# Threshold search of a sparse feed-forward layer: one row on 64 partitions, or two halves of it on 128

## The chip, the cores and the metric

One Trainium2 chip, one core. The time is the device time of one execution in microseconds. Five engines work in parallel and meet through semaphores: TensorE (matmuls and transposes; PE in the profile), VectorE (DVE), ScalarE (ACT), GpSimd (POOL), and SyncE (SP), which issues the loads here.

## What is computed

A perceiver of two layers on x of 2 x 32 x 512 with a context of 2 x 512 x 512, all float32: layer norm and cross attention (32 heads, 8 of keys and values, 128 wide), a sparse feed-forward block, a small gated block, then cross attention with normed queries and keys, causal self attention, and a block with ternary weights. The change is in the sparse feed-forward block:

```python
s = jax.nn.silu(jnp.einsum('bsh,ih->bsi', x, w_gate))      # 64 rows of I = 1376
_, idx = jax.lax.top_k(-jnp.abs(s), int(0.5 * I))          # the 688 smallest of each row
s = s.at[rows, idx].set(0.0)
s = s * jnp.einsum('bsh,ih->bsi', x, w_up)
return jnp.einsum('bsi,hi->bsh', s, w_down)
```

Of equal magnitudes those with the lower index are dropped first.

## The kernel before

T = 64 rows (2 x 32), I1 = 1376 columns, HALF = 688, CW = 344, P = 128, IT = 11 column tiles, KDROP = 688. All engines run programs written out by hand that meet through semaphores. `bank_plan` fixes one order in which the three PSUM banks bankA are used; each use is a named piece of work (a tile of keys, of values, a transposed weight tile). `fills["search"]` is the list of such pieces that TensorE works through while VectorE searches: key and value tiles of layer 1 (line 520) and transposes of the tiles of w_down, w12 and w3 (`weight_tile`, lines 612 and 614). SP loads those weights in `stage_order` into eight buffers (line 398), each when the tile eight before it has been transposed; ACT copies the transposed tiles out (line 922).

The gate matmuls (line 780) put columns 0 to 687 of the 64 rows on partitions 0 to 63 of bankS and columns 688 to 1375 on partitions 64 to 127; the up matmuls do so in bankTO. ACT takes the Silu of each half (line 1064), writing both to `gs` on partitions 0 to 63, so that a row lies on one partition, and then the magnitudes (`mag`, line 1067) and the up values (line 1070). POOL multiplies up by gs (line 1161). POOL also makes the low parts of split weights in this stretch (line 1129, 128 x 1024).

VectorE looks for the exact threshold of each row, the 688th smallest magnitude, by bisection over its bits. Upper 16 bits: a mask (line 1409), then 15 steps of three dependent instructions: count what is below `cand` with an accumulator (line 1414), compare the count with KDROP (line 1415), update `cand` (line 1416). Between the loops a count, `need`, and three passes that keep the lower 16 bits of the ties (lines 1420 to 1425). Lower bits: 16 steps of the same form (lines 1428 to 1430), with `need` as a pointer for the bound. `link` puts a semaphore wait behind each instruction. After the loops (lines 1433 to 1446) the threshold is put together, two comparison passes, a running sum of the ties (scan, line 1443), their selection, and the product with up, which releases TensorE.

TensorE then transposes the result in 11 tiles (line 791), VectorE copies them to sT (lines 1451 to 1455), and 11 matmuls with dT (line 800, two instructions each) fill the two halves of bankW, which VectorE adds to the residual (lines 1221, 1222). Layer norms and the rest follow in a chain. Most of layer 1 is the unit of cross attention: scores, exponential, line 1314 for the division, transposes, outputs.

Of the kernel before, what the change touches and what calls it, by code (L numbers as in the profile page):

```python
# [25 lines left out]
BF16 = mybir.dt.bfloat16  # L26
U32 = mybir.dt.uint32
U16 = mybir.dt.uint16
# [4 lines left out]
P = 128  # L33
# [11 lines left out]
CW = HALF // 2  # L45
AKV, AD = 8, 16
# [34 lines left out]
def bank_plan():  # L81
# [47 lines left out]
    w_tiles = [(n, t) for n, c in (("wd", IT), ("w12", 8), ("w3", 4)) for t in range(c)]  # L129
# [26 lines left out]
def perceiver(nc, cst, at, x, ctx_4096, L0_xattn_Wq, L0_xattn_bq, L0_xattn_Wkv, L0_xattn_bkv, L0_xattn_Wo,  # L156
# [7 lines left out]
    with ExitStack() as stack:  # L164
# [60 lines left out]
        dT = late[:, 0:IT * D].rearrange("p (t n) -> p t n", t=IT)  # L225
# [17 lines left out]
        gs, up, mag = [work[0:T, i * I1:(i + 1) * I1] for i in range(3)]  # L243
        junk = work[0:T, 3 * I1:3 * I1 + HALF].bitcast(BF16)
        sT = bitw[:, :, :].rearrange("p a n -> p (a n)")[:, 0:IT * T].rearrange("p (t n) -> p t n", t=IT)

        hi16, lo16 = [bitw[0:T, :, :].rearrange("p a n -> p (a n)").bitcast(U16)[:, i * I1:(i + 1) * I1]
# [83 lines left out]
        def tile_rows(t):  # L331
            return min(P, I1 - t * P)


# [12 lines left out]
        def _(sp):  # L347
# [36 lines left out]
            def load_stage(n):  # L384
# [5 lines left out]
                if kind == "wd":  # L390
                    r = tile_rows(t)
                    dst = dst.rearrange("p (a n) -> p a n", a=4)[:, :, 0:r]
                    src = L0_attn_w_down[:, t * P:t * P + r].rearrange("(a p) n -> p a n", p=P)
# [29 lines left out]
            for n in stage_order[2 * IT + STG:3 * IT + STG]:  # L423
                load_stage(n)
            load_kv((1, 2))
            for n in stage_order[3 * IT + STG:]:
                load_stage(n)
# [23 lines left out]
        def _(pe):  # L451
# [151 lines left out]
            def weight_tile(name):  # L603
# [4 lines left out]
                r = P if kind in ("w12", "w3") else tile_rows(t)  # L608
# [178 lines left out]
            for n, ts in enumerate((range(8), range(8, IT))):  # L787
                a = take(("sT", n))
                for t in ts:
                    r = tile_rows(t)  # L790
# [4 lines left out]
            emptied(pe, ("wd", IT - 2))  # L795
            emptied(pe, ("wd", IT - 1))
# [121 lines left out]
        def _(act):  # L918
# [31 lines left out]
            def general(name):  # L950
# [40 lines left out]
                elif kind == "wd":  # L991
                    r = tile_rows(name[1])
                    copy(name, dT[0:r, name[1], :], a[0:r, :])
# [69 lines left out]
            for h in range(2):  # L1063
# [532 lines left out]
```

## Time and profile before

| | |
|---|---|
| runs | 496.02, 498.12, 497.71 us, median 497.71 |
| span of the profiled execution, first to last instruction | 494.6 us |
| busy: PE, DVE, ACT, POOL | 441.7, 233.4, 175.3, 78.9 us |
| chain that ended last: PE, DVE, DMA | 67%, 22%, 4% of the span |
| of it lines 1428, 1414, 1416 | 5%, 5%, 2% |
| mean granted clock of TensorE | 0.958 of full |

The profiled execution's own time is not given apart from its span; the three runs are others. The median is 3.1 us above the span, which leaves out what lies around the first and the last instruction. A row of a timeline gives start and duration in microseconds, engine, line, operation, output and input, and in brackets how long the engine was idle before it and what ended that. A row of the groups gives the number of instructions behind an x, then their busy time in us and the mean of one in ns, then the idle time before them in us.

### The profile page before, as it was taken

The numbers are of one execution on the slowest core, as the hardware profiler recorded it, in microseconds if no ns is written. First come the engines' busy times: TensorE is split into PE (matmuls) and PEld (weight loads), VectorE is DVE, ScalarE is ACT, GpSimd is POOL, SyncE is SP. The second block draws the span as 40 slices with busy tenths as digits, with TensorE's granted clock in tenths as the row PEclk, the third lists the DMA queues.
The fourth block names the chain that finished last, engine by engine and source line by source line (L and its number), as shares of the span: only waits on it lengthen the run. The fifth ranks groups of instructions, "written<-read, shape, count | busy, mean of one in ns | idle before, by whom it ended". The sixth has DMA issues, their size and how long they took to land.

```text
span 494.6 us, 7397 instructions
## 1 busy us (share of the span) xinstructions
PE 441.7 (89%) x2856; PEld 331.2 (67%) x2856; DVE 233.4 (47%) x496; ACT 175.3 (35%) x517; POOL 78.9 (16%) x89
## 2 busy tenths in 40 slices
PE   6999999999999799999991039999999999999984
PEld 5596894795796676799990016577656866865652
DVE  4213232233133442899999962133542443643555
ACT  3312412322322434557672002136436326343020
POOL 4311011011012002214032001030133004000001
PEclk9999999999999899999997558999999999999998
DMA  8953302900930983045306000595646513040000
GB/s 302 365 204 114 142 1 85 342 2 1 313 112 5 340 250 119 3 122 154 125 6 235 14 2 0 172 357 195 234 121 225 188 52 119 2 170 1 0 1 11
DMA packets 40290, 64.37 MB, mean 130 GB/s; under 512 B 2398, under 2 KB 20990, under 8 KB 40256
## 3 DMA queue, kind: packets, MB, share of 16 engines
q1 hardware_dynamic: 39776, 63.64, 37.4%
q8 instruction: 23, 0.38, 0.3%
q10 hardware_dynamic: 224, 0.23, 0.2%
q14 instruction: 11, 0.09, 0.1%
q0 software_dynamic: 256, 0.04, 0.0%
HBM read 63.77 MB, written 0.13 MB: 129 GB/s over the span
## 4 chain that ended last, share of the span: by engine, by line
PE 67%; DVE 22%; DMA 4%; ACT 2%; issue 2%; SPq 1%; POOL 1%; POOLq 0%; DVEq 0%
PE bankA L520 28%; PE bankTO L697 6%; PE bankW L714 6%; DVE work L1428 5%; PE bankA L500 5%; DVE work L1414 5%; PE bankS L668 5%; PE bankTO L677 3%; DMA wq_sb<-in_L_attn_w_gate 2%; DMA wq_sb<-in_L_xattn_Wq 2%; DVE small L1416 2%; PE bankW L800 2%; PE bankA L614 2%; PE bankA L565 1%; PE bankTO L701 1%
## 5 line engine op out<-in xcount | busy, mean ns | idle before, releaser
L520 PE MATMUL bankA<-wv_hi,ctx_hi 128*128 128x256 f32 x256 | 74.7, 292 | 0.0
L520 PE MATMUL bankA<-wv_hi,ctx_lo 128*128 128x256 f32 x256 | 72.4, 283 | 0.0
L520 PE MATMUL bankA<-wv_lo,ctx_hi 128*128 128x256 f32 x256 | 72.4, 283 | 0.0
L520 PEld LDWEIGHTS bankA<-wv_hi,ctx_hi 128*128 128x128 f32 x256 | 49.0, 192 | 3.1 <-issue 2.6
L520 PEld LDWEIGHTS bankA<-wv_lo,ctx_hi 128*128 128x128 f32 x256 | 49.1, 192 | 0.6 <-issue 0.5
L520 PEld LDWEIGHTS bankA<-wv_hi,ctx_lo 128*128 128x128 f32 x256 | 49.0, 192 | 0.0
L946 ACT ACTIVATE knat<-bankA 128x128 f32<-128x128 f32 x64 | 16.9, 288 | 66.6 <-PE bankA L520 66.6
L1202 DVE COPY kv<-bankA 128x512 f32<-128x512 f32 (+1 forms) x22 | 14.8, 678 | 50.7 <-PE bankA L520 45.6
L520 PE MATMUL bankA<-wk_hi,ctx_hi 128*128 128x256 f32 x128 | 37.1, 290 | 0.0
L697 PE MATMUL bankTO<-work,kv 128*128 128x128 f32 x256 | 35.7, 283 | 1.0 <-ACT work L1018 0.8
L520 PE MATMUL bankA<-wk_lo,ctx_hi 128*128 128x256 f32 x128 | 36.2, 283 | 0.0
L520 PE MATMUL bankA<-wk_hi,ctx_lo 128*128 128x256 f32 x128 | 36.2, 283 | 0.0
L1129 POOL TENSOR_TENSOR wk_lo<-wk_in,wk_hi 128x1024 fp32r<-128x1024 f32 x8 | 19.0, 2374 | 104.5 <-ACT wk_hi L933 104.5
L697 PEld LDWEIGHTS bankTO<-work,kv 128*128 128x128 f32 x256 | 32.0, 195 | 4.9 <-issue 2.8
L1006 ACT ACTIVATE work<-bankS,small 128x512 f32<-128x512 f32 x32 | 21.9, 686 | 31.8 <-DVE small L1304 22.1
L668 PE MATMUL bankS<-kv,work 128*128 128x512 f32 x64 | 31.8, 599 | 0.0
L1018 ACT ACTIVATE work<-bankTO 128x512 f32<-128x512 f32 x32 | 19.1, 597 | 34.8 <-PE bankTO L677 34.6
L922 ACT ACTIVATE kv<-bankA 128x512 f32<-128x512 f32 (+1 forms) x39 | 22.7, 599 | 23.4 <-PE bankA L520 12.1
L500 PE MATMUL bankA<-wq_sb,xT 128*64 128x512 f32 x128 | 29.8, 599 | 1.1 <-issue 0.6
L714 PE MATMUL bankW<-wo_sb,work 128*64 128x512 f32 x128 | 29.7, 600 | 0.0
L791 PE MATMUL bankA<-csts,work 64*128 64x64 f32 (+1 forms) x11 | 1.4, 316 | 30.0 <-DVE work L1446 30.0
L520 PE MATMUL bankA<-ctx_hi,wk_hi 128*128 128x512 f32 x64 | 28.0, 437 | 0.0
(229 smaller groups left out, 868.0 us busy)
## 6 DMA issues: line engine op xcount, KB each, us to landing
wo_sb<-in_L_xattn_Wo SPq DMA_DIRECT2D x8, 2048.0 KB, 9.0
wq_sb<-in_L_xattn_Wq SPq DMA_DIRECT2D x7, 2048.0 KB, 8.8
wk_in<-in_L_xattn_Wk SPq DMA_DIRECT2D x8, 512.0 KB, 7.3
wv_in<-in_L_xattn_Wv SPq DMA_DIRECT2D x8, 512.0 KB, 8.2
wq_sb<-in_L_ffn_w SPq DMA_DIRECT2D x12, 256.0 KB, 3.6
wq_sb<-in_L_attn_w_gate SPq DMA_DIRECT2D x10, 256.0 KB, 5.4
wq_sb<-in_L_attn_w_up SPq DMA_DIRECT2D x10, 256.0 KB, 6.1
wq_sb<-in_L_attn_w_down SPq DMA_DIRECT2D x10, 256.0 KB, 4.1
```

Source lines behind the costliest of these rows:

```text
L500: mm = pe.matmul(a[h * T:(h + 1) * T, :], xT[:, k, :], wq_sb[:, k, h * 512:(h + 1) * 512], start=(k == 0), stop=(k == KT - 1))
L520: mm = pe.matmul(dst, st(a, k), mv(b, k), start=(k == 0 and n == 0), stop=(k == KT - 1 and n == 2))
L668: mm = pe.matmul(bankS[:, n % 2, :], q, kT_of(slot)[:, j, b, 0:S], start=True, stop=True)
L697: mm = pe.matmul(o, v_of(slot)[:, 4 * b + k, c], PT[:, n % 2, k, :], start=(k == 0), stop=(k == 3 and not layer))
L714: mm = pe.matmul(bankW[half * T:(half + 1) * T, :], oT[:, h, :], wo_sb[:, h, :], start=first, stop=last)
L922: act.activation(dst, src, ACT.Copy).then_inc(empties(name), 1)
L946: q = act.activation(dst[0:rows, h * HD:(h + 1) * HD], bank(name)[0:rows, h * HD:(h + 1) * HD], ACT.Square, accum_out=sm(64 + 4 * (m % 4) ...
L1006: e = act.activation(Pr[:, r, 0:S], bankS[:, r, :], ACT.Exp, bias=sm(8 * r), accum_out=sm(8 * r + 1))
L1018: act.activation(PT[:, r, :, :], bankT.rearrange("p (k g) -> p k g", k=4), ACT.Copy)\
L1129: pool.tensor_tensor(lo[:, :, :], src[:, :, :], hi[:, :, :].bitcast(F32), ALU.subtract)\
L1414: link(dve.tensor_scalar(junk, hi16, cand, 0.0, ALU.is_lt, ALU.add, accum_out=cnt))
L1428: link(dve.tensor_scalar(junk, lo16, low, 0.0, ALU.is_gt, ALU.add, accum_out=cnt))
```

## The change

The row stays split as the matmuls leave it: `gs`, `up`, `mag`, `junk`, `hi16` and `lo16` become 128 x 688, with columns 0 to 687 of a row on partition r and the others on partition 64 + r. Silu, up copy, masks, counts, scan and products each run once over 128 partitions. A count is then a partial one, so each step copies the counts of the upper half to the lower and of the lower to the upper (`other_half`, two copies of 64 x 1) and the comparison adds both before it compares. The next candidate without the correction (`after`) is made by an instruction with no wait in front of it. After the scan the lower half's number of ties is taken from the upper half's quota. The transposes become 6 of 128 x 128 (NJ = 6), and since each column tile of a half has its own rows of w_down, there are ND = 12 tiles of w_down instead of 11, the twelfth in `bitw[:, 2, :]`, and 12 matmuls.

```diff
+NJ = -(-HALF // P)
+ND = 2 * NJ
...
-        gs, up, mag = [work[0:T, i * I1:(i + 1) * I1] for i in range(3)]
-        junk = work[0:T, 3 * I1:3 * I1 + HALF].bitcast(BF16)
+        gs, up, mag = [work[:, i * HALF:(i + 1) * HALF] for i in range(3)]
+        junk = work[:, 3 * HALF:3 * HALF + CW].bitcast(BF16)
...
-            for n, ts in enumerate((range(8), range(8, IT))):
+            for n, js in enumerate((range(4), range(4, NJ))):
                 a = take(("sT", n))
-                for t in ts:
-                    r = tile_rows(t)
-                    mm = pe.transpose(a[0:r, (t % 8) * T:(t % 8 + 1) * T], gs[:, t * P:t * P + r], ident[0:T, 0:T])
+                for j in js:
+                    r = half_rows(j)
+                    mm = pe.transpose(a[0:r, (j % 4) * P:(j % 4 + 1) * P], gs[:, j * P:j * P + r], ident)
                 mm.then_inc(a_full, 1)
...
-            for t in range(IT):
-                r, half = tile_rows(t), t % 2
-                mm = pe.matmul(bankW[half * T:(half + 1) * T, :], sT[0:r, t, :], dT[0:r, t, :],
-                               start=(t < 2), stop=(t >= IT - 2))
+            for j in range(NJ):
+                r = half_rows(j)
+                for h in range(2):
+                    mm = pe.matmul(bankW[h * T:(h + 1) * T, :], sT[0:r, j, h * T:(h + 1) * T], dT(2 * j + h)[0:r, :],
+                                   start=(j == 0), stop=(j == NJ - 1))
...
-            for h in range(2):
-                act.activation(gs[:, h * HALF:(h + 1) * HALF].rearrange("p (c n) -> p c n", c=2),
-                               bankS[h * T:(h + 1) * T, :, 0:CW], ACT.Silu).then_inc(silu_done, 1)
-            act.wait_ge(silu_done, 2)
+            act.activation(gs.rearrange("p (c n) -> p c n", c=2), bankS[:, :, 0:CW], ACT.Silu).then_inc(silu_done, 1)
+            act.wait_ge(silu_done, 1)
...
+            def other_half(src):
+
+                link(dve.tensor_copy(other[0:T, :], src[T:P, :]))
+                link(dve.tensor_copy(other[T:P, :], src[0:T, :]))
...
+            def narrow(what, bound, op, goal, step, up):
+
+                ins = dve.tensor_scalar(junk, what, bound, 0.0, op, ALU.add, accum_out=cnt)
+                ins.then_inc(dve_chain, 1)
+                chain[0] += 1
+                nxt = step / 2 if step > 1.0 else 0.0
+                link(dve.tensor_scalar(after, bound, -up * nxt, None, ALU.add))
+                other_half(cnt)
+                link(dve.tensor_scalar(flip, cnt, other, goal, ALU.add, ALU.is_ge))
+                link(dve.scalar_tensor_tensor(out=bound, in0=flip, scalar=up * step, in1=after,
+                                              op0=ALU.mult, op1=ALU.add))
...
             for bit in range(14, -1, -1):
-
-                step, after = float(1 << bit), float(1 << (bit - 1)) if bit else 0.0
-                link(dve.tensor_scalar(junk, hi16, cand, 0.0, ALU.is_lt, ALU.add, accum_out=cnt))
-                link(dve.tensor_scalar(flip, cnt, float(KDROP), step, ALU.is_ge, ALU.mult))
-                link(dve.scalar_tensor_tensor(out=cand, in0=cand, scalar=after, in1=flip,
-                                              op0=ALU.add, op1=ALU.subtract))
+                narrow(hi16, cand, ALU.is_lt, float(KDROP), float(1 << bit), -1.0)
...
             for bit in range(15, -1, -1):
...
+                narrow(lo16, low, ALU.is_gt, need, float(1 << bit), 1.0)
...
+            link(dve.tensor_copy(other[T:P, :], mag[0:T, HALF - 1:HALF]))
+            link(dve.tensor_tensor(tie[T:P, :], tie[T:P, :], other[T:P, :], ALU.subtract))
             link(dve.scalar_tensor_tensor(out=mag, in0=mag, scalar=tie, in1=gs, op0=ALU.is_gt, op1=ALU.mult))
```

The counts before `need` and `tie` get `other_half` and a sum as well.

## Rows read from the trace of the kernel before

**Rows 1.** TensorE's timeline, 291 to 302 us: start, duration, instruction, idle before.

```profile
291.06 1.43 PE L791 MATMUL bankA<-csts,work 64*128 64x64 f32 x11 [29.99 <-DVE work L1446]
293.46 8.31 PE L800 MATMUL bankW<-late,bitw 128*64 128x512 f32 x22 [0.96 <-DVE bitw L1451]
```

**Rows 2.** Busy time by engine in TensorE's gap; its columns:

```profile
core 0: us, PE busy (x) PEld busy (x) DVE busy (x) ACT busy (x) POOL busy (x), PEclk, DMA share, GB/s
262.00:291.00 29.00, 0.00 (x0) 0.00 (x0) 27.81 (x44) 2.33 (x7) 3.54 (x3) 0.56 0.21 78
```

**Rows 3.** VectorE's timeline: first step, first passes after the loops' starts.

```profile
200.50 1.64 DVE L1414 TENSOR_SCALAR_CACHE_REDUCE work<-bitw,small 64x1376 bf16<-64x1376 uint16 x1
202.07 0.08 DVE L1414 DVE_READ_ACCUMULATOR work<-bitw,small 64x1 f32 x1
202.18 0.14 DVE L1415 TENSOR_SCALAR small<-small 64x1 f32<-64x1 f32 x1
202.36 0.15 DVE L1416 SCALAR_TENSOR_TENSOR small<-small 64x1 f32<-64x1 f32 x1
202.55 1.64 DVE L1414 TENSOR_SCALAR_CACHE_REDUCE work<-bitw,small 64x1376 bf16<-64x1376 uint16 x1
...
242.40 1.64 DVE L1428 TENSOR_SCALAR_CACHE_REDUCE work<-bitw,small 64x1376 bf16<-64x1376 uint16 x1
...
278.73 1.64 DVE L1433 TENSOR_SCALAR_CACHE_REDUCE work<-bitw,small 64x1376 bf16<-64x1376 uint16 x1
```

**Rows 4.** VectorE's groups by shape: count, busy us, mean ns, idle before.

```profile
L1245 DVE COPY work<-bankA 32x256 f32<-32x256 f32 x8 | 3.4, 422 | 1.5 <-POOL small L1117 1.3
...
L1429 DVE TENSOR_SCALAR small<-small 64x1 f32<-64x1 f32 x16 | 3.3, 205 | 0.6
...
L1557 DVE TENSOR_SCALAR kv<-xn,small 64x512 f32<-64x512 f32 x1 | 0.5, 538 | 0.0
```

**Rows 5.** VectorE's groups by shape: the update of the first loop.

```profile
L1416 DVE SCALAR_TENSOR_TENSOR small<-small 64x1 f32<-64x1 f32 x15 | 9.1, 605 | 0.5
```

**Rows 6.** POOL's timeline, its long runs from 203 to 269 us.

```profile
204.22 3.17 POOL L1161 TENSOR_TENSOR work<-work 64x1376 f32<-64x1376 f32 x1 [8.81 <-ACT work L1070]
...
223.56 2.37 POOL L1129 TENSOR_TENSOR wk_lo<-wk_in,wk_hi 128x1024 fp32r<-128x1024 f32 x1 [2.20 <-ACT wk_hi L933]
...
229.42 2.40 POOL L1129 TENSOR_TENSOR wv_lo<-wv_in,wv_hi 128x1024 fp32r<-128x1024 f32 x1 [3.49 <-ACT wv_hi L933]
...
254.43 2.37 POOL L1129 TENSOR_TENSOR wk_lo<-wk_in,wk_hi 128x1024 fp32r<-128x1024 f32 x1 [2.20 <-ACT wk_hi L933]
...
265.81 2.34 POOL L1129 TENSOR_TENSOR wv_lo<-wv_in,wv_hi 128x1024 fp32r<-128x1024 f32 x1 [2.19 <-ACT wv_hi L933]
```

**Rows 7.** VectorE's timeline in a POOL run.

```profile
229.71 0.14 DVE L1415 TENSOR_SCALAR small<-small 64x1 f32<-64x1 f32 x1
229.88 1.95 DVE L1416 SCALAR_TENSOR_TENSOR small<-small 64x1 f32<-64x1 f32 x1
```

**Rows 8.** VectorE's groups by shape: passes at several rates and sizes.

```profile
L1443 DVE TENSOR_TENSOR_SCAN work<-work 64x1376 f32<-64x1376 f32 x1 | 3.0, 3018 | 0.0
...
L1235 DVE TENSOR_TENSOR work<-bankA,small 128x512 f32<-128x512 f32 x4 | 2.8, 691 | 18.7 <-POOL small L1117 18.7
...
L1445 DVE TENSOR_TENSOR work<-work 64x1376 f32<-64x1376 f32 x1 | 1.6, 1582 | 0.0
...
L1441 DVE TENSOR_SCALAR work<-work,small 64x1376 f32<-64x1376 f32 x1 | 0.9, 929 | 0.0
```

**Rows 9.** ScalarE's groups by shape, 190 to 206 us: the Silu.

```profile
L1064 ACT ACTIVATE work<-bankS 64x688 f32<-64x688 f32 x2 | 1.5, 739 | 0.1
```

**Rows 10.** VectorE's timeline: two instructions with no wait between them.

```profile
483.32 0.14 DVE L1208 TENSOR_SCALAR small<-small 64x1 f32<-64x1 f32 x1
483.39 0.47 DVE L1548 TENSOR_SCALAR kv<-xres,small 64x512 f32<-64x512 f32 x1
```

**Rows 11.** Timelines of POOL and VectorE in layer 0.

```profile
116.35 2.36 POOL L1129 TENSOR_TENSOR wv_lo<-wv_in,wv_hi 128x1024 fp32r<-128x1024 f32 x1 [6.71 <-ACT wv_hi L933]
...
117.77 1.23 DVE L1314 TENSOR_SCALAR work<-work,small 128x512 f32<-128x512 f32 x1
```

More of the change, by code:

```diff
@@ L128, in bank_plan @@
     c2 = c2[:7] + [c2[8], c2[7]] + c2[9:]
-    w_tiles = [(n, t) for n, c in (("wd", IT), ("w12", 8), ("w3", 4)) for t in range(c)]
+    w_tiles = [(n, t) for n, c in (("wd", ND), ("w12", 8), ("w3", 4)) for t in range(c)]
     search, n = [], 0
@@ L224, in perceiver, with dT @@
         uT = late[:, 0:KT * I1].rearrange("p (k i) -> p k i", k=KT)
-        dT = late[:, 0:IT * D].rearrange("p (t n) -> p t n", t=IT)
+        def dT(t):
+            return late[:, t * D:(t + 1) * D] if t < IT else bitw[:, 2, :]
         w3T = late[:, IT * D:(IT + 4) * D].rearrange("p (k n) -> p k n", k=KT)
@@ L332, in tile_rows, with half_rows @@
             return min(P, I1 - t * P)
+        def half_rows(j):
+            return min(P, HALF - j * P)
         splits = [(0, p) for p in range(NP)] + [(1, p) for p in range(NP)]
@@ L422, in _ @@
             load_kv((1, 1))
-            for n in stage_order[2 * IT + STG:3 * IT + STG]:
+            for n in stage_order[2 * IT + STG:2 * IT + ND + STG]:
                 load_stage(n)
             load_kv((1, 2))
-            for n in stage_order[3 * IT + STG:]:
+            for n in stage_order[2 * IT + ND + STG:]:
                 load_stage(n)
@@ L607, in weight_tile @@
                 pe.wait_ge(d_st[i % STG], 16 * (i // STG + 1))
-                r = P if kind in ("w12", "w3") else tile_rows(t)
+                r = P if kind in ("w12", "w3") else half_rows(t // 2) if kind == "wd" else tile_rows(t)
                 a = take(name)
@@ L991, in general @@
                 elif kind == "wd":
-                    r = tile_rows(name[1])
-                    copy(name, dT[0:r, name[1], :], a[0:r, :])
+                    r = half_rows(name[1] // 2)
+                    copy(name, dT(name[1])[0:r, :], a[0:r, :])
                 elif kind in ("w12", "w3"):
@@ L1405, in _, with count @@
             hi_half, lo_half = [gs.bitcast(U16).rearrange("p (n two) -> p n two", two=2)[:, :, i] for i in (1, 0)]
-            cand, cnt, flip, tie = sm(100, 1, T), sm(101, 1, T), sm(102, 1, T), sm(103, 1, T)
-            low, need = sm(104, 1, T), sm(105, 1, T)
-            dve.wait_ge(silu_done, 2)
+            cand, cnt, flip, tie, low, need, other, after = [sm(100 + i) for i in range(8)]
+            def other_half(src):
+                link(dve.tensor_copy(other[0:T, :], src[T:P, :]))
+                link(dve.tensor_copy(other[T:P, :], src[0:T, :]))
+            def count(what, bound, op):
+                link(dve.tensor_scalar(junk, what, bound, 0.0, op, ALU.add, accum_out=cnt))
+            def narrow(what, bound, op, goal, step, up):
[8 more added lines that the diff above has]
+                                              op0=ALU.mult, op1=ALU.add))
+            dve.wait_ge(silu_done, 1)
             link(dve.tensor_scalar(hi16, hi_half, 0x7FFF, None, ALU.bitwise_and))
@@ L1426, in _ @@
             for bit in range(15, -1, -1):
-                step, after = float(1 << bit), float(1 << (bit - 1)) if bit else 0.0
-                link(dve.tensor_scalar(junk, lo16, low, 0.0, ALU.is_gt, ALU.add, accum_out=cnt))
-                link(dve.tensor_scalar(flip, cnt, need, step, ALU.is_ge, ALU.mult))
-                link(dve.scalar_tensor_tensor(out=low, in0=low, scalar=after, in1=flip,
-                                              op0=ALU.subtract, op1=ALU.add))
-            link(dve.tensor_scalar(junk, lo16, low, 0.0, ALU.is_gt, ALU.add, accum_out=cnt))
-            link(dve.tensor_tensor(tie, need, cnt, ALU.subtract))
+                narrow(lo16, low, ALU.is_gt, need, float(1 << bit), 1.0)
+            count(lo16, low, ALU.is_gt)
+            other_half(cnt)
+            link(dve.tensor_tensor(tie, cnt, other, ALU.add))
+            link(dve.tensor_tensor(tie, need, tie, ALU.subtract))
             link(dve.tensor_scalar(flip.bitcast(U32), cand, 65536.0, None, ALU.mult))
```

40 lines of the change are left out of this document (20 added, 20 removed).

## The prediction

> **What bounds the kernel now.** I read the page's chain first (in the table above): mostly TensorE, and a fifth VectorE, where the search runs. TensorE's timeline says where that share lies: before the transposes of line 791 TensorE waits 29.99 us for the product of line 1446 [rows 1]. So the filler matmuls put beside the search end at 291.06 - 29.99 = 261.1 us and the search goes on to 291.0. In that hole nothing runs on TensorE and its granted clock is 0.56 of full on average [rows 2]. Whatever shortens the VectorE chain from the Silu to line 1446 is worth its full length, until 30 us are gone.
>
> How is that chain built? The first step of the search [rows 3]: the counting pass starts at 200.50, its accumulator is read from 202.07, line 1415 follows at 202.18, line 1416 at 202.36, and the next pass starts at 202.55. The period is 2.05 us, 1.64 of them in the pass. Each small instruction costs about 0.15 us and 0.03 behind its semaphore, so 0.18. In the second loop the small comparison has a pointer for its bound and takes 0.205 [rows 4], period 2.11. There are 15 and 16 steps.
>
> The sums of these, 30.8 and 33.8 us, are less than the loops last. The rest are **holds**. Line 1416 has a mean of 605 ns [rows 5] where its instance in the step took 0.15: 15 x 0.45 = 6.75 us. The second loop lasts from the pass at 242.40 to that at 278.73 [rows 3], 36.3, so 2.5 are held. POOL's timeline shows who holds: POOL's product of line 1161 and four subtractions of line 1129 [rows 6]. Line 1415 at 229.71 runs in 0.14 in the middle of the POOL run that began at 229.42, but line 1416, with two tensors to read, starts at 229.88 and lasts 1.95, to POOL's end at 231.82 [rows 7]. The counting passes, with one tensor each, I take as not held: with 1.64 for each of them and the holds of line 1416 the first loop comes out at 200.5 + 30.8 + 6.75 = 238.05.
>
> **The change, part by part.** Rate: a product of 1376 columns takes 1.582 and one of 512 columns 0.691, although the latter runs on 128 partitions and the former on 64 [rows 8]. So a column costs 1.03 ns whatever the number of partitions, and 688 columns fewer save 0.71 us, once for each one-rate pass. The doubled-rate ones (line 1441, 929 ns [rows 8]) save half, 0.35.
>
> 1. *ACT, before the search.* Two Silus of 64x688 at 0.739 [rows 9] become one of 128x688: 0.75 saved, all on the path. First mask (line 1409) at double rate: 0.35. The first count starts at 199.4 instead of 200.5. Line 1070 also becomes one copy; it waits for its matmuls, so POOL's product starts one such copy, 0.75, sooner than 204.22 and lasts half of 3.17.
>
> 2. *A step.* Removed: 0.71 of the pass. Added: the instruction that makes `after`, two copies between the halves; the comparison gains a pointer (`other`), the update stays. `after` has no wait in front of it. Such a pair is in the trace: an instruction that starts at 483.32 and takes 0.14, and the next already at 483.39 [rows 10]. So `after` starts 0.07 behind the accumulator's read, and costs 0.14 instead of 0.18. The copies are not in the trace. From below a copy of one element can't be under the 0.145 of line 1415. Line 1245 copies 256 columns between partition halves in 0.422 [rows 4], less 256 x 1.03 ns leaves 0.158, which is the upper end by this row: crossing halves costs nothing seen here. I take 0.15 and a gap, 0.18 each. The comparison with one pointer takes 0.205 (0.24 with the gap). With two pointers, in the second loop, line 1557 has 0.538 for 512 columns at double rate [rows 4], less 0.265 leaves 0.27 (0.305 with the gap). The update is 0.19. Counted from the start of the pass: read of the accumulator 0.86, `after` 0.93, copies 1.11 and 1.29, comparison 1.47, update at 1.71 or 1.775, next pass at 1.90 or 1.965. A step gives back only 0.15. Loops: 15 x 0.15 + 16 x 0.145 = 4.6 us.
>
> The Trainium skill, "VectorE: DVE Perf Modes", section on the errata of SBUF-source operations, speaks against this edit: every instruction pays a fixed latency, so tiles should be 512 elements or more. The trace agrees in kind (0.145 for one element); this rule is why 0.71 saved leaves 0.15.
>
> 3. *Between the loops.* Before 4.35 us, from that 238.05 to 242.40 [rows 3]. Saved: 0.71 on the count; the three passes over 16-bit data (lines 1422 to 1424) have no row here and save between nothing and 0.71 each; I take 0.35, 0.18 and 0.35, since line 1441 with wider data has the double rate. Added: two copies and a sum, 0.54. Net 1.05, 3.3 left.
>
> 4. *After the loops,* 12.3 us before, from 278.73 [rows 3] to 291.06 [rows 1]. Saved: count 0.71, lines 1441 and 1442 0.35 each, the scan 1.43 (3018 ns is twice 1.03 for each column and 0.15, so two columns' time for one [rows 8]), lines 1444 to 1446 0.71 each. Added: two copies, a sum, then the carry's copy and its subtraction, 0.91. Net 4.1, 8.2 left.
>
> 5. *Holds.* With the steps above I place the updates against POOL's runs [rows 6], taken as fixed, since TensorE and ACT set them. Updates stand at 201.1 + 1.90k. The third comes at 204.9, just as POOL's shortened product ends: 0.1 (before 2.8). The thirteenth at 223.9 is held to 225.96, 1.9. The fifteenth, at 229.60, falls 0.18 inside the run of 229.42 and is held to 231.85, 2.1. First loop over at 231.9. Second loop from 235.2, updates at 237.0 + 1.965k: the tenth at 254.66, again just inside, held to 256.83, 2.0. The last run comes 0.45 later than 265.81, because a twelfth down tile stands in front of it (four transposes of 128 columns; the eleven of 64 took 1.43 at the low clock [rows 1], so four of twice the width at the full one about 0.5); it ends near 268.6 and holds the fifteenth update from 266.7, 1.8. Second loop over at 270.6. Holds 7.9 instead of 9.3.
>
> 6. *The end.* 270.6 + 8.2 = 278.8 for the last product, 12.2 us sooner. TensorE's filler with its extra tile ends at 261.6, so it still waits 17 us: the tile is hidden by this wait, and would cost 0.45 if the wait were gone. Its load, on SP's queue, its copy on ACT and its buffer (a free third of bitw) are hidden in the same hole. Behind the product: six transposes of 128 columns instead of eleven of 64, even; the copies of sT 0.06 more; and twelve matmul pairs instead of eleven. The 22 took 8.31, 0.38 each with the clock low for most of it [rows 1, 2]; two more cost 0.4 (if the clock is up by then) to 0.8, I take 0.5. Net 12.2 - 0.55 = 11.65. From there on each load and matmul is started by what precedes it in the same chain, so the rest slides forward as it is.
>
> The profiled span of 494.6 becomes 482.95. The median shown is 3.1 above that span; I carry it over: 497.7 - 11.65 = **486.0**, -2.3%.
>
> **The rivals.**
> - *A. The holds slip* (faster). Two updates stand only 0.2 inside a POOL run. If the step is 0.02 shorter, both start before it; the first loop then ends at 229.6, and the sum between the loops is held 0.9 instead, the second loop ends with the last run, at 268.65. Gain 1.95 more: 484.1. Against: it takes both margins. Chance 0.22.
> - *B. The copies are held too.* Line 1314, which has one tensor but runs at double rate, starts at 117.77 in a POOL run that ends at 118.71 and takes 1.23: held [rows 11]. Line 1415, one element, was not [rows 7]. Placed as in 5, holds on the copies end the second loop 0.85 later: 486.9. The Trainium skill, same page, section on two Vector instructions with no wait between them, says that an instruction in a two-port mode reads through an interface shared with GpSimd, and its tier table has a float copy in that mode; by that rule it is this rival. Chance 0.10.
> - *C. The exchange costs more than the pass saves* (slower). Place: the two copies of each step, each dependent on the last, in a form that no row shows. A gain of 11.65 over 31 steps is 0.376 a step, so from 0.19 more on each copy it decides; at 0.45 for a copy (about that of line 1245 with all its columns) 31 x 0.54 = 16.7 is lost: 502.8. The fixed part of that row speaks against it. Chance 0.05.
> - *D. The gain is stopped downstream,* at a load that keeps its time while the chain moves up. The weights for layer 1 are asked for by 268.6 and used after 291, so 12 us fit; against it stands also that every later load is released by the chain. It would give about 495 to 497. Chance 0.04.
>
> **How the numbers follow.** My forecast has 0.59, with 485 to 488.5 as its own range (the two extra matmuls, 0.02 a step, the clock's return, the 2 us between runs shown). A 0.22, B 0.10, C 0.05, D 0.04. The range of 8 in 10 reaches down to A with a step that is also 0.03 shorter, 482.5, and up to copies that cost 0.05 more each (3 us), 489.5. A difference of 0.5% (2.5 us) is about what can be told from none here. Faster by more: 0.59 + 0.22 + 0.10 = 0.91. Same: 0.04 of D and 0.01 of C. Slower: 0.04.
>
> **What would show it.** The pass at 0.92 us on 128x688; copies at 0.15; the update's start to start 1.90 and 1.965 where not held; the sum of holds 6 to 8; the wait in front of line 791's successor at 17 us; product to product -12.2. If a copy reads over 0.3, or the wait is above 25, I was wrong in part 2; if the wait is 17 and the span has not moved by 11, D.

## The result and the profile after

The changed kernel takes 481.25 us (479.57 to 482.68, 4 runs) against 497.56 (496.02 to 498.12, 4 runs): ratio 0.968, 95% interval [0.965, 0.971], so 16.3 us less. The forecast was 486.0 in a range of 482.5 to 489.5; the sign was right, the gain was larger than it allowed. Its profiled execution has a span of 478.8 us and took 480.63. In every run here whose span and time are both known they lie about 1.8 us apart. By that the profiled execution before (span 494.6) took about 496.4 (an estimate), and some 1.3 of the 3.1 us up to the median are not time around the first and the last instruction: that execution was faster than the median.

Three stretches split the span. From the start to the first mask: 199.48 us before, 199.30 after. From the first mask (line 1409, now 1435) to the end of the last product (line 1446, now 1470): 91.5 and 75.9. From there to the end: 203.6 and 203.6. All but 0.2 us of the gain is in the second.

TensorE's timeline of the changed kernel, in the form of [rows 1]:

```profile
275.30 1.54 PE L799 MATMUL bankA<-csts,work 128*128 128x128 f32 x6 [13.16 <-DVE work L1470]
```

TensorE waits 13.2 us instead of 30.0. Its filler work, with the twelfth down tile, ends at 262.1, and the last product at 275.2. The first step of the changed search, VectorE's timeline, beside [rows 3]:

```profile
199.98 0.93 DVE L1424 TENSOR_SCALAR_CACHE_REDUCE work<-bitw,small 128x688 bf16<-128x688 uint16 x1
200.83 0.08 DVE L1424 DVE_READ_ACCUMULATOR work<-bitw,small 128x1 f32 x1
200.83 0.15 DVE L1428 TENSOR_SCALAR small<-small 128x1 f32<-128x1 f32 x1
201.01 0.15 DVE L1415 COPY small<-small 64x1 f32<-64x1 f32 x1
201.20 0.15 DVE L1416 COPY small<-small 64x1 f32<-64x1 f32 x1
201.38 0.21 DVE L1430 TENSOR_SCALAR small<-small 128x1 f32<-128x1 f32 x1
201.63 0.16 DVE L1431 SCALAR_TENSOR_TENSOR small<-small 128x1 f32<-128x1 f32 x1
201.82 0.93 DVE L1424 TENSOR_SCALAR_CACHE_REDUCE work<-bitw,small 128x688 bf16<-128x688 uint16 x1
```

The pass of 688 columns on 128 partitions is 0.93, and the two copies 0.15 each, one behind the other every 0.18 to 0.19. What I had not forecast stands in the second and third line: the read of the accumulator and the instruction that makes `after` start at the same 200.83. The first copy follows at 1.03 after the pass's start, not 1.11, and the period is 1.845 instead of 1.90 (1.91 instead of 1.965 in the second loop).

VectorE's groups from 198 to 276 us, for sizes and mean durations (compare [rows 8]):

```profile
L1424 DVE TENSOR_SCALAR_CACHE_REDUCE work<-bitw,small 128x688 bf16<-128x688 uint16 x31 | 28.8, 929 | 1.1
...
L1415 DVE COPY small<-small 64x1 f32<-64x1 f32 x33 | 4.9, 149 | 1.1
...
L1470 DVE TENSOR_TENSOR work<-work 128x688 f32<-128x688 f32 x1 | 0.9, 874 | 0.0
...
L1464 DVE TENSOR_TENSOR_SCAN work<-work 128x688 f32<-128x688 f32 x1 | 1.6, 1592 | 0.0
```

The halves behave by the rates that [rows 8] give: scan 3018 to 1592 ns, product 1582 to 874. What is left to read are the holds. VectorE's timeline, all instances that were held, one copy that ran beside POOL (225.27), and three updates that a POOL run did not meet (224.04, 228.21, 254.66):

```profile
205.32 0.41 DVE L1431 SCALAR_TENSOR_TENSOR small<-small 128x1 f32<-128x1 f32 x1
...
224.04 0.16 DVE L1431 SCALAR_TENSOR_TENSOR small<-small 128x1 f32<-128x1 f32 x1
...
225.27 0.15 DVE L1415 COPY small<-small 64x1 f32<-64x1 f32 x1
...
225.89 0.64 DVE L1431 SCALAR_TENSOR_TENSOR small<-small 128x1 f32<-128x1 f32 x1
...
228.21 0.16 DVE L1431 SCALAR_TENSOR_TENSOR small<-small 128x1 f32<-128x1 f32 x1
...
230.13 2.59 DVE L1445 TENSOR_SCALAR bitw<-work 128x688 uint16<-128x688 uint16 x1
...
254.66 0.16 DVE L1431 SCALAR_TENSOR_TENSOR small<-small 128x1 f32<-128x1 f32 x1
...
256.56 0.83 DVE L1431 SCALAR_TENSOR_TENSOR small<-small 128x1 f32<-128x1 f32 x1
...
267.16 2.07 DVE L1459 TENSOR_TENSOR small<-small 128x1 uint32<-128x1 uint32 x1
```

POOL's timeline, its five long runs (compare [rows 6]):

```profile
204.03 1.69 POOL L1166 TENSOR_TENSOR work<-work 128x688 f32<-128x688 f32 x1 [8.05 <-ACT work L1076]
...
224.14 2.37 POOL L1134 TENSOR_TENSOR wk_lo<-wk_in,wk_hi 128x1024 fp32r<-128x1024 f32 x1 [2.20 <-ACT wk_hi L942]
...
229.95 2.40 POOL L1134 TENSOR_TENSOR wv_lo<-wv_in,wv_hi 128x1024 fp32r<-128x1024 f32 x1 [3.44 <-ACT wv_hi L942]
...
255.00 2.37 POOL L1134 TENSOR_TENSOR wk_lo<-wk_in,wk_hi 128x1024 fp32r<-128x1024 f32 x1 [2.20 <-ACT wk_hi L942]
...
266.88 2.34 POOL L1134 TENSOR_TENSOR wv_lo<-wv_in,wv_hi 128x1024 fp32r<-128x1024 f32 x1 [2.19 <-ACT wv_hi L942]
```

Read together: the update at 205.32 waits for the end of the run of 204.03, and so on. Over their own durations the five lose 0.25, 0.48, 2.07, 0.67 and 1.91, together 5.4 us, where the kernel before lost 9.4. Two of the five are no longer updates. Line 1445 is a mask over 688 columns with one tensor, which waits for the run's end at 232.35 and then works through its columns, and line 1459 is a sum of two one-column tensors behind the second loop. The copy at 225.27 ran in 0.15 in the middle of a POOL run.

### The profile page after: what moved, and what is told of

Read it like the earlier page. It is cut to its first block, busy times and chain, and to the rows that moved or that the text cites. A ratio compares the mean times of both kernels' runs of the same rounds, so it can differ in the third digit from the quotient of the medians.

```text
span 478.8 us, 7501 instructions
## 1 busy us (share of the span) xinstructions
PE 440.9 (92%) x2857; PEld 329.4 (69%) x2857; DVE 215.6 (45%) x597; ACT 173.6 (36%) x516; POOL 77.7 (16%) x89
## 4 chain that ended last, share of the span: by engine, by line
PE 69%; DVE 19%; DMA 4%; issue 2%; ACT 2%; SPq 1%; POOL 1%; POOLq 0%; DVEq 0%
PE bankA L528 29%; PE bankTO L705 6%; DVE work L1424 6%; PE bankW L722 6%; PE bankA L508 5%; PE bankS L676 5%; PE bankTO L685 3%; DMA wq_sb<-in_L_xattn_Wq 2%; DMA wq_sb<-in_L_attn_w_gate 2%; PE bankW L809 2%; DVE small L1430 2%; PE bankA L622 1%; PE bankA L573 1%; DVE small L1431 1%; PE bankTO L709 1%
## 5 line engine op out<-in xcount | busy, mean ns | idle before, releaser
L1424 DVE TENSOR_SCALAR_CACHE_REDUCE work<-bitw,small 128x688 bf16<-128x688 uint16 x31 | 28.8, 929 | 1.1
```

The costliest lines, as they stand in the source:

```text
L1424: ins = dve.tensor_scalar(junk, what, bound, 0.0, op, ALU.add, accum_out=cnt)
```

## The experiments

Lengths below are from the start of the first mask to the end of the last product: the entry into the search differs by up to 3.3 us between profiled executions of kernels with the same program up to there (197.5 to 200.9), and a whole span mixes that in. Of the kernel before the length is 91.5, of the changed one 75.9.

**The change without the holds.** Two kernels, before and changed, with the five POOL runs cut to one column. Left out are most of the up product and of the low parts of two weight splits; the search sees the same data.

```diff
-                    pool.tensor_tensor(lo[:, :, :], src[:, :, :], hi[:, :, :].bitcast(F32), ALU.subtract)\
+                    w = 1 if (layer, p) in ((1, 1), (1, 2)) else 2 * HD
+                    pool.tensor_tensor(lo[:, :, 0:w], src[:, :, 0:w], hi[:, :, 0:w].bitcast(F32), ALU.subtract)\
                         .then_inc(lo_done, 1)
...
-            pool.tensor_tensor(up, up, gs, ALU.mult).then_inc(gu_done, 1)
+            pool.tensor_tensor(up[:, 0:1], up[:, 0:1], gs[:, 0:1], ALU.mult).then_inc(gu_done, 1)
```

> Changed kernel with the five long POOL runs of the search stretch cut to one column each (the product of line 1166 and the four subtractions of line 1134), so most of the up product and of the low parts of two splits are left out. Theory (holds): no update, mask or sum on VectorE is held any more; the 5.4 us of holds go, the last product (line 1470) ends at 269.9 instead of 275.2 and the span falls by 5.4 us to 473.4. Rival (the long instances have another cause, such as the fetch of instructions): the update keeps instances of 0.4 to 2 us and the span stays within 1 us of 478.8.

> Kernel before with the same five POOL runs cut to one column, the same work left out. Theory (holds): 9.4 us of holds go, line 1416 has a mean of 155 ns instead of 605, the last product ends at 281.6 instead of 291.0, span 485.2. Against q_after the change is then worth 281.6 - 269.9 + 0.6 (the changed kernel enters the search 0.6 us later) = 12.3 us in the chain, which is its work alone; the other 3.9 us of the 16.3 are luck with the holds. Rival (the change gains by its work alone): the difference of the two quiet kernels stays at 15 to 16 us.

Measured lengths: 82.16 for the kernel before and 70.60 for the changed one; with their POOL runs 91.52 and 75.94. So the holds are 9.4 and 5.3 us, as expected. The expected spans (473.4 and 485.2) were missed, at 471.3 and 484.4, by the entry and by what follows the search. The groups of the update, first of the kernel before, then of the changed one, both without the runs:

```profile
L1417 DVE SCALAR_TENSOR_TENSOR small<-small 64x1 f32<-64x1 f32 x15 | 2.3, 152 | 0.5
```

```profile
L1432 DVE SCALAR_TENSOR_TENSOR small<-small 128x1 f32<-128x1 f32 x31 | 4.9, 160 | 1.1
```

The mean of line 1416 in [rows 5] was 605 ns. Without the runs it is 152 (line 1417 of that kernel), and the long instances are gone, so the rival of another cause fell. The expectation of 12.3 us for the work of the change alone comes out as 82.16 - 70.60 = 11.56, and 0.75 for the Silu that lies ahead of the mask. The rest of the 15.6 us in this length, 4.0, is the holds. Of spans this comparison would have said 484.4 - 471.3 = 13.1, since the entry was 2.2 us sooner in one of them, where the Silu explains only 0.75.

**What the missing wait is worth.** On the quiet changed kernel:

```diff
-                ins = dve.tensor_scalar(junk, what, bound, 0.0, op, ALU.add, accum_out=cnt)
-                ins.then_inc(dve_chain, 1)
-                chain[0] += 1
+                link(dve.tensor_scalar(junk, what, bound, 0.0, op, ALU.add, accum_out=cnt))
```

> q_after with a wait between the count and the instruction that makes `after`. Theory: `after` starts together with the read of the accumulator when it has no wait (both at 200.83), 0.08 to 0.12 us earlier than behind a wait; with the wait a step takes 1.93 to 1.96 instead of 1.845, 31 steps 2.6 to 3.6 us more, the last product at 272.4 to 273.4. Rival (a wait costs nothing on one engine): the step stays at 1.85.

VectorE's timeline, one step: pass, read, `after`, next pass.

```profile
200.20 0.93 DVE L1425 TENSOR_SCALAR_CACHE_REDUCE work<-bitw,small 128x688 bf16<-128x688 uint16 x1
...
201.06 0.08 DVE L1425 DVE_READ_ACCUMULATOR work<-bitw,small 128x1 f32 x1
...
201.18 0.15 DVE L1427 TENSOR_SCALAR small<-small 128x1 f32<-128x1 f32 x1
...
202.17 0.93 DVE L1425 TENSOR_SCALAR_CACHE_REDUCE work<-bitw,small 128x688 bf16<-128x688 uint16 x1
```

`after` now starts 0.12 behind the read instead of together with it; the period is 1.97, the length 74.38, 3.8 us more or 0.122 a step, a little over what I expected. So a wait on the own engine's semaphore is not free where the instruction in front is a pass with an accumulator.

**The price of the exchange.** On the quiet changed kernel, the copies in the steps left out; the comparison adds the own partial count twice, so the thresholds are others:

```diff
-                other_half(cnt)
-                link(dve.tensor_scalar(flip, cnt, other, goal, ALU.add, ALU.is_ge))
+                link(dve.tensor_scalar(flip, cnt, cnt, goal, ALU.add, ALU.is_ge))
```

> q_after without the exchange in the steps: no copies, the comparison adds the own partial count twice, so the thresholds differ from the reference's. Theory: 31 x 2 copies at 0.183 from start to start go, a step takes 1.48 and 1.54, the last product ends 11.3 us sooner than in q_after. Rival (the copies across halves hide part of what follows, or the instruction behind them pays for them): less than 9 or more than 13 us.

Length 59.3, 11.3 less than 70.6. The exchange costs 0.365 a step, two instructions with nothing hidden in them. This kernel also shows the other side of the wait: the last product ends at 258.5, before the filler, and TensorE does not wait for it at all but transposes 3.4 us later, when the filler is through. Its timeline, transposes and down matmuls:

```profile
261.91 0.82 PE L799 MATMUL bankA<-csts,work 128*128 128x128 f32 x6
263.85 5.08 PE L809 MATMUL bankW<-late,bitw 128*64 128x512 f32 x21 [1.12 <-DVE bitw L1475]
```

The transposes take 0.82 instead of 1.54 and the first 21 down matmuls 5.08 instead of 7.75, at a granted clock of 1.00.

**Two copies that don't depend on each other.** On the changed kernel:

```diff
-                link(dve.tensor_copy(other[0:T, :], src[T:P, :]))
+                dve.tensor_copy(other[0:T, :], src[T:P, :]).then_inc(dve_chain, 1)
+                chain[0] += 1
                 link(dve.tensor_copy(other[T:P, :], src[0:T, :]))
```

> Changed kernel with no wait between the two copies of an exchange (they don't depend on each other). If the second copy starts as early behind the first as `after` does behind its neighbour, a step falls by 0.08 us to 1.77 and 1.83. If it is held until the first has ended, because it reads and writes other partitions than the first (which the Trainium skill, VectorE: DVE Perf Modes, section on two Vector instructions with no wait between them, says), a step falls by 0.03 at most. In both cases the last product moves by less than 0.5 us, as the last POOL run pins it; what the steps save becomes hold (5.3 to 7.9 us).

VectorE's timeline, both copies:

```profile
201.75 0.15 DVE L1415 COPY small<-small 64x1 f32<-64x1 f32 x1
201.93 0.15 DVE L1417 COPY small<-small 64x1 f32<-64x1 f32 x1
```

The second copy starts 0.18 behind the first, as with the wait; the period stays 1.845, the length 75.95. The second of the two possibilities holds: these two copies, which start in different partitions, don't overlap. The Trainium skill, page VectorE: DVE Perf Modes, section on two Vector instructions with no wait between them, has a rule for this: an instruction whose input or output starts in another group of 32 partitions than the last one's starts only when all earlier ones have ended. By that rule the second copy is held and `after`, which starts on partition 0 as the pass and the read do, is not; the trace agrees in both places (0.18 behind the first copy, 0.00 behind the read). That the partitions are the reason is not shown by a run: none has two such copies on the same partitions without a wait.

**A delay in front of the search.** 20 memsets of one column before the first loop:

```diff
+            for _ in range(20):
+                link(dve.memset(cand, float(1 << 14)))
```

> Changed kernel with 20 dependent memsets of one column put in front of the first loop, 0.1 us each, so 2.0 us more work on the path. Theory (POOL's runs gate the search): placing the steps of 1.845 and 1.91 against the five POOL runs, the last run, which held line 1459 for 1.9 us, takes up most of the delay: from the first mask to the last product 75.9 + 0.8 = 76.7 us, with 4.2 us of holds instead of 5.3. Rival (the path is a plain sum): 77.9.

Measured length 78.25, near the rival's 77.9 and far from 76.7: the forecast of this run failed. But the trace shows that the delay itself was mispriced. VectorE's timeline: the 20 memsets, the first pass, and two of the instances that were held.

```profile
200.36 2.44 DVE L1438 MEMSET small<- 128x1 f32 x20
...
202.83 0.93 DVE L1424 TENSOR_SCALAR_CACHE_REDUCE work<-bitw,small 128x688 bf16<-128x688 uint16 x1
...
230.41 2.30 DVE L1431 SCALAR_TENSOR_TENSOR small<-small 128x1 f32<-128x1 f32 x1
...
269.03 0.56 DVE L1431 SCALAR_TENSOR_TENSOR small<-small 128x1 f32<-128x1 f32 x1
```

The first pass starts 3.18 after the mask, where it was 0.68: the delay is 2.5 us, not 2.0. An estimate with 2.5, the instruction times of `q_after` placed against this run's POOL runs, gives holds of 1.43, 0.49, 2.14, 0.72 and 0.38 and a length of 78.26. The trace has 1.43 at 204.48, 0.49 at 226.23, 2.14 at 230.41, 0.74 at 256.85 and 0.40 at 269.03. So the single holds bear out how updates and POOL's runs meet, after the fact and not as forecast. The length alone would not: a plain sum with 2.5 gives 78.4. The holds don't absorb a delay as a rule: this one cost 2.3 of its 2.5.

**The kernel before, with an update that POOL doesn't hold.** Two lines, nothing else:

```diff
-                link(dve.scalar_tensor_tensor(out=cand, in0=cand, scalar=after, in1=flip,
-                                              op0=ALU.add, op1=ALU.subtract))
+                link(dve.tensor_scalar(cand, cand, after, flip, ALU.add, ALU.subtract))
...
-                link(dve.scalar_tensor_tensor(out=low, in0=low, scalar=after, in1=flip,
-                                              op0=ALU.subtract, op1=ALU.add))
+                link(dve.tensor_scalar(low, low, after, flip, ALU.subtract, ALU.add))
```

> Kernel before with the update of both loops written as a TENSOR_SCALAR (the candidate is the only tensor, the correction a pointer) instead of a SCALAR_TENSOR_TENSOR with two tensors; same values. Theory: a small instruction with one tensor is not held by POOL, so the five holds (9.4 us) vanish from the updates, while each of 31 updates costs 0.06 more for its pointer (0.15 to 0.21): the last product 7.5 us sooner, 490.0 us, half of the change's gain without the change. Rival (any pointer or small instruction is held alike): the mean of the update stays above 0.5 us and the time at 497 to 499.

VectorE's timeline, an update in the middle of a POOL run (222.45 to 224.82), and groups:

```profile
224.38 0.20 DVE L1416 TENSOR_SCALAR small<-small 64x1 f32<-64x1 f32 x1
...
L1416 DVE TENSOR_SCALAR small<-small 64x1 f32<-64x1 f32 x15 | 3.1, 205 | 0.5
...
L1428 DVE TENSOR_SCALAR small<-small 64x1 f32<-64x1 f32 x16 | 3.3, 205 | 0.6
```

No update lasts over 0.21, though the runs of POOL are as before. A counting pass that starts at 222.52, inside the same POOL run, takes its 1.64 too. Length 83.8, 7.7 less, as expected. Time 488.55 (486.40 to 490.82) against 496.74, ratio 0.983 [0.979, 0.987]. The gain is clear of the noise, though it may be under 2%, and half of the change's gain comes from the choice of an opcode.

**POOL's last run out of the way.** On the changed kernel:

```diff
+            pool.wait_ge(s_done, 1)
             split_lo(1, 2, "V")
```

> Changed kernel with POOL's last long run (the low part of the value weights of pair 2) put behind the last product, while TensorE transposes; same values. Theory: the hold of 1.9 us on line 1459 goes, the last product comes 1.9 us sooner and nothing waits for the run, which is needed only behind the 7.7 us of down matmuls: 479.3 us. Rival (the run now delays what follows): as the changed kernel or above, 481.3 to 483.

POOL's run and the sum that it had held (POOL's timeline, then VectorE's):

```profile
272.07 2.35 POOL L1134 TENSOR_TENSOR wv_lo<-wv_in,wv_hi 128x1024 fp32r<-128x1024 f32 x1 [8.72 <-DVE work L1471]
...
265.82 0.16 DVE L1460 TENSOR_TENSOR small<-small 128x1 uint32<-128x1 uint32 x1
```

Length 74.03, 1.9 less, as expected. The time is 477.76 (476.63 to 478.28), ratio to the kernel before 0.962 [0.959, 0.964]; I expected 479.3. Of the 1.5 us beyond that, the kernel before was 0.8 lower in this round (496.74 instead of 497.56), and the stretch behind the last product was 0.7 shorter in the profiled execution (10.0 us to the first addition instead of 10.8), which lies within its variation.

**Both, another step, and the clock.** `fold` on top of that rewrites the step so that no update reads two tensors and `after` goes:

```diff
-                link(dve.tensor_scalar(after, bound, -up * nxt, None, ALU.add))
-                other_half(cnt)
-                link(dve.tensor_scalar(flip, cnt, other, goal, ALU.add, ALU.is_ge))
-                link(dve.scalar_tensor_tensor(out=bound, in0=flip, scalar=up * step, in1=after,
-                                              op0=ALU.mult, op1=ALU.add))
+                for a, b in ((slice(0, T), slice(T, P)), (slice(T, P), slice(0, T))):
+                    g = goal if isinstance(goal, float) else goal[b, :]
+                    link(dve.tensor_scalar(other[a, :], cnt[b, :], -1.0, g, ALU.mult, ALU.add))
+                link(dve.tensor_scalar(flip, cnt, other, step, ALU.is_ge, ALU.mult))
+                if up < 0:
+                    link(dve.tensor_scalar(bound, bound, nxt, flip, ALU.add, ALU.subtract))
+                else:
+                    link(dve.tensor_scalar(bound, bound, nxt, flip, ALU.subtract, ALU.add))
```

> defer, with another form of the step: the exchange writes the goal less the other half's partial count (a TENSOR_SCALAR in place of the copy), the comparison scales by the step, and the update is a TENSOR_SCALAR with one tensor; `after` goes; same values. Theory: a step costs 0.97 + 0.18 + 0.18 + 0.245 + 0.245 = 1.82 in the first loop and 0.13 more in the second (pointer to the goal) = 1.95, about as now, and no update is held; with what is left held on wider passes the first mask to the last product takes 73.3 us instead of 74.0. Rival (POOL holds any small instruction with a pointer): 75 or more.

Its length is 73.3 (one run, 476.0 us), the forecast. No update is held, and the steps take 1.84 and 1.96. One hold of 2.1 us is left: the product of two 16-bit tensors over 688 columns between the loops takes 2.60 instead of 0.52, until POOL's run of 228.16 ends at 230.66. `keep` is the deferred kernel with dummy matmuls in TensorE's wait, `best` the folded one with them:

```diff
+            pe.wait_ge(silu_done, 1)
+            keep_clock(40)
             pe.wait_ge(s_done, 1)
```

> defer, with 40 dummy matmuls of 128x512 on TensorE (the kernel's own keep_clock) between the last filler and the wait for the last product; same values. Theory: they fill 8.6 of the 11.2 us wait, the granted clock stays up, and transposes to the last down matmul take 7.2 us as in q_nocopy, where TensorE did not wait, instead of 9.9: 2.7 us less, 475.1 us, nothing else moved. Rival (the clock at half is not what those matmuls cost): 477.3 to 478.

> fold with the 40 dummy matmuls: both gains, 0.7 and 2.7 us below defer, 474.3 us, ratio to before 0.953. If fold gains nothing it is as keep, 475.1.

`keep`: 476.82 (474.53 to 480.28), ratio 0.961 [0.957, 0.966]. `best`: 475.94 (474.95 to 478.32), ratio 0.959 [0.957, 0.962]. Neither is at the 475.1 and 474.3 of the forecasts, and neither can be told by its time from the kernel without the dummies (`defer` 477.76, `fold` 476.0). Busy time by engine and granted clock (third from the right) while the down matmuls run, of `keep`:

```profile
core 0: us, PE busy (x) PEld busy (x) DVE busy (x) ACT busy (x) POOL busy (x), PEclk, DMA share, GB/s
276.00:280.00 4.00, 4.00 (x14) 1.48 (x12) 0.00 (x0) 0.00 (x0) 0.00 (x0) 0.64 0.84 262
```

And of `best`, with its transposes and down matmuls on TensorE:

```profile
276.00:280.00 4.00, 4.00 (x20) 1.40 (x18) 0.00 (x0) 0.00 (x0) 0.00 (x0) 1.00 0.79 262
...
273.21 0.88 PE L801 MATMUL bankA<-csts,work 128*128 128x128 f32 x6 [1.45 <-DVE work L1474]
...
275.21 5.08 PE L811 MATMUL bankW<-late,bitw 128*64 128x512 f32 x21 [1.12 <-DVE bitw L1479]
```

In `keep` the clock fell to 0.64 on average in that stretch, in `best` it stayed up. In front of it TensorE waited 2.15 and 1.13 us in `keep`, 1.45 and 1.12 in `best`. From the end of the last product to the first addition to the residual it was 9.3 us and 7.6, where `defer` has 10.0 and `fold` 10.5. So in this stretch the dummies gave 0.7 us in one execution and 2.9 in the other; 2.7 were forecast.

Of the 2.9 us of `best`, 1.2 are lost again further on. The last four matmuls of the program, first of `fold`, then of `best`:

```profile
468.06 1.05 PE L923 MATMUL bankA<-bitw,kv 128*64 128x512 bf16 x4 [0.52 <-DVE kv L1587]
```

```profile
467.87 1.85 PE L925 MATMUL bankA<-bitw,kv 128*64 128x512 bf16 x4 [0.52 <-DVE kv L1589]
```

In `fold` they run at a granted clock of 1.00 and it falls behind them; in `best` it falls as they begin (1.00 from 465.0 to 467.8, 0.50 from 468.0 to 469.7), which costs 0.8. The other 0.4 arises near 343 us, and its cause is open.

```diff
-            keep_clock(40)
+            keep_clock(44)
...
+            keep_clock(4)
             emptied(pe, ("sT", 0))
```

> best, with 44 dummy matmuls in the wait instead of 40 and 4 more between the last transpose and the down matmuls, where TensorE waits 1.1 us for the copies of sT; same values. In keep the granted clock fell again in the down matmuls, after a wait of 2.15 and one of 1.13 us; in best, with 1.45 and 1.12, it did not. Theory: with shorter waits the clock stays up in every run, and from the last product to the first addition to the residual it is 7.5 to 8.3 us each time: 475.0 us or a little under, with less spread than the 474.95 to 478.32 of best. Rival (the dummies delay what follows): over 476.5.

476.24 (474.23 to 476.95), ratio 0.957 [0.954, 0.959] to 497.02 of its own round. The forecast of 475.0 was missed, and the rival's 476.5 not reached. The stretch after the last product is again 7.6, the waits 0.58 and 0.21, the mean clock 0.990 to 0.993 in all five runs (0.983 to 0.993 in those of `best`). The spread is a little smaller (2.7 us instead of 3.4, five runs each); the median is not lower than `best`'s. Both beat the changed kernel by about 5 us.

## Why the prediction was wrong

The forecast was 11.65 us off the span; it was 15.8. The step that failed is the length of a search step, which the forecast had 0.055 us too long, and with it the holds, whose places follow from that length. By its own steps:

1. **ACT and the first mask.** One Silu of 0.74 instead of two, the mask 0.52, as forecast. The profiled execution entered the search 0.6 us later by what lies ahead of the change (the first addition to the residual before it is at 186.82 and was at 186.24), so only 0.2 of the 0.75 shows in the span.

2. **A step: this term was mis-sized.** The prediction had "`after` starts 0.07 behind the accumulator's read, and costs 0.14 instead of 0.18". It starts together with the read, and the period is 0.055 shorter than forecast in both loops: 31 x 0.055 = 1.7 us (the two loops of `q_after` are 6.2 us shorter than those of `q_before`, 1.6 more than the 4.6 forecast). The row I took it from, [rows 10], is a pair without an accumulator. `q_linked` prices the missing wait at 0.122 a step, where I had 0.04; of these 0.08 us 0.055 are left in the period, as the four instructions behind it take 0.025 more together than forecast. The copies and the comparison with two pointers came in at their forecast: the copies 0.149 and 0.147 on average, and 0.365 a step for both by `q_nocopy`.

3. and 4. **Between and behind the loops.** Forecast 5.5 with the first mask. `q_before` less `q_after` gives 11.56, of which the loops make 6.3 (15 x 0.205 + 16 x 0.20): 5.3 measured. The mask made 0.34 of it, the stretch between the loops 1.02 and the one behind them 3.97, where 0.35, 1.05 and 4.1 were forecast.

5. **Holds: the step that failed.** The prediction's "Holds 7.9 instead of 9.3" became 5.3 instead of 9.4, 2.6 us. The way it works was right: who holds, which instructions, until when. The places were not, because they follow from the period. It held the thirteenth update for 1.9 and put others 0.18 and 0.2 us inside the runs of 229.42 and 254.43. POOL's runs came 0.5 to 0.6 us later than in that sum, but so did the first count (199.98 instead of 199.4), so this moved nothing against each other. With steps 0.055 shorter the thirteenth got in at 224.04, 0.1 before the run of 224.14, which held the next one for 0.5 only; the fifteenth, at 228.21, had passed before the run of 229.95, which held the mask of line 1445 instead, a pass of a kind that the placement did not count among the held; the run of 255.00 missed the update at 254.66 and caught the next near its end; and the last run held the sum of line 1459 for 1.9, where the forecast had an update held for 1.8.

   I named this as rival A, gave it 0.22 for 484.1, and set the lower edge of the range by it (482.5, where A with 31 steps 0.03 shorter sums to 483.1); but I let the phase vary around a step that I took as nearly known, and A's 484.1 leaves out that a shorter step gains by itself as well.

   Steps 2 and 5 are one error counted twice. An estimate shows it: the instruction times of `q_after`, placed against the five POOL runs of the changed kernel, with instructions of two tensors and wide ones of one tensor held to a run's end, give a length of 75.95 with 5.4 us of holds, as measured; with 0.055 added to each step they give 80.3 and 8.0, which is the forecast's 7.9 and 4.3 us (1.7 + 2.6) more. By the same placement a step up to 0.05 shorter would have left the length at 75.95, since the last run sets the end, and one 0.02 longer would have cost 2.3 us. So how the steps fell against POOL's runs is luck: 4.0 of the 15.6 us are holds, and the change did not aim at them.

6. **The end.** I added 0.55 for the twelfth pair and the copies. Measured 0.0: from the last product to the first addition to the residual it is 10.8 in both. The 24 down matmuls took 8.2 us, where the 22 had taken 8.3; the extra pair has no measurement of its own. The granted clock came back 8.4 us after TensorE resumed before, 7.9 after, and 5.5 in `q_before`. Busy time and granted clock of the changed kernel (columns as in [rows 2]), in TensorE's wait and then where the clock comes back:

```profile
262.00:275.00 13.00, 0.14 (x2) 0.00 (x0) 12.13 (x31) 3.22 (x13) 3.54 (x3) 0.66 0.56 207
278.00:283.00 5.00, 5.00 (x14) 1.46 (x14) 0.00 (x0) 0.00 (x0) 0.00 (x0) 0.50 0.01 3
283.00:284.00 1.00, 1.00 (x8) 0.42 (x6) 0.00 (x0) 0.00 (x0) 0.00 (x0) 0.91 0.00 0
```

The kernel before, two such stretches behind its wait:

```profile
294.00:299.00 5.00, 5.00 (x14) 1.58 (x12) 0.00 (x0) 0.00 (x0) 0.00 (x0) 0.50 0.01 3
299.00:300.00 1.00, 1.00 (x6) 0.27 (x4) 0.00 (x0) 0.00 (x0) 0.00 (x0) 0.78 0.00 0
```

That 0.6 us is within what the clock's return varies (from the last product to the first addition it took 9.4 to 10.8 us in the kernels in which TensorE waited without dummies), so it has no cause in the change that these runs show.

Sum: 11.65 + 1.7 + 2.6 + 0.6 - 0.6 (entry) - 0.2 (steps 3 and 4) = 15.75 of 15.8. The median moved by 0.5 more, within the spread of the runs: it is 2.45 above the span after, where the forecast carried over 3.1.

Of the rivals, B fell: a copy ran in 0.15 beside POOL (225.27 above), so a copy of one column is not held. A wide instruction with one tensor was: line 1445, over 688 columns, lost 2.07 us to POOL's run. C fell by the same 0.15 and by `q_nocopy`'s 0.365 a step for both. D fell: the stretch behind the search kept its length.

## What to carry over

An instruction that two engines contend for makes the time of a chain depend on phases. Before pricing such a chain, count the holds as a term of their own, ask what a step 3% shorter or longer does to them, and let the range cover both ends; then see whether an opcode with one tensor, or a later start of the other engine's run, takes them away. The opcode was worth 7.7 us on the kernel before, with its cost of about 0.05 us an update already taken off.

Where a pass is halved by using all partitions, what is left is small instructions in a chain: 0.18 us each, two for the exchange. Half of 0.71 us went back into it.

## What the runs showed of the hardware

- An instruction behind a pass with an accumulator, with no wait and on the same partitions, starts with the read of the accumulator (both at 200.83); with a wait it starts 0.12 later.
- Two one-column copies that start in different partitions don't overlap without a wait either (0.18 from start to start, each 0.15 long, `unlinked`).
- POOL's subtraction of 128x1024 holds VectorE's instructions with two tensors even at one column (0.64 and 0.83 instead of 0.16), and also a mask with one tensor over 688 columns of 16-bit data (2.59 instead of 0.52). It does not hold counting passes (1.64 at 222.52 in `b_ts`), one-column comparisons ([rows 7]), one-column copies (0.15 at 225.27) or updates with a pointer (0.20 at 224.38 in `b_ts`).
- A chain of one-column memsets costs 0.122 us each (2.44 us for 20); a single one in front of a pass costs 0.10.
- TensorE's granted clock fell to half in `keep` behind waits of 2.15 and 1.13 us with six transposes between them, and not in `best` behind 1.45 and 1.12. What decides it these runs don't show. Where TensorE had waited without dummies, it came back 5.5 to 8.4 us after TensorE resumed (`q_before`, the kernel before).
